# Order of the step matrix's turns, its square and the weight powers, and two moves in the attention stage

### Which function is being tuned?

```python
# layer 0: eight Euler steps of  f = alph*0.5*(adj@h - h) + h@w_eff - h + x0
h = x @ fc_in_w.T + fc_in_b
w_eff = w * clip(d, 0, 1) @ w.T
for _ in range(8):
    ax = einsum('nm,bmd->bnd', adj, h)
    h = h + dt * (alph * 0.5 * (ax - h) + h @ w_eff - h + x0)
x = layernorm(x + h)
...
# layer 2: causal attention with one head
q, k, v = split(x @ Wqkv)
y = (softmax(where(causal, q @ k.T * scale + adj, NEG)) @ v) @ Wo
x = layernorm(x + y)
# layer 3: two relu(adj @ (x @ W)) products, then LSTMs over windows
```

### What does the change do?

The turns of all four rows come directly behind the first weight power. The first two row blocks of the square are formed side by side, column block by column block, each waiting only for its own block; the second weight power stands behind the first group of eight products, the third behind the second group. ScalarE copies the powers out at other places of its order, and one power has another PSUM bank. In the attention stage TensorE's value products of the second sample stand before the second sample's scores, where they stood between the two samples' turns, and VectorE makes the first sample's low part between the two halves of the second sample's statistics, where it came behind both.

```diff
-        POWERBANK, ... = (6, 6, 6, 1), ...
+        POWERBANK, ... = (6, 6, 3, 1), ...
...
 # ScalarE
+            def weight_power(k):
+                a, z = ((0, 1), (1, 2), (2, 4), (4, STEPS))[k]
+                act.wait_ge(s["p_pe"], k + 1)
+                copy(Wp[:, a * P:z * P], ps[:, POWERBANK[k], 0:(z - a) * P], "p_act")
             for t in range(NT):
-                if t < 3:
-                    a, z = ((0, 1), (1, 2), (2, 4))[t]
-                    act.wait_ge(s["p_pe"], t + 1)
-                    copy(Wp[:, a * P:z * P], ps[:, POWERBANK[t], 0:(z - a) * P], "p_act")
+                if t < 2:
+                    weight_power(t)
                 act.wait_ge(s["m_row"], t + 1)
                 copy(Mnh[:, t, :], Mn[:, t, :], "mn_hi")
             for t in range(NT):
                 act.wait_ge(s["m_tr"], NT * (NT - 1) + t + 1)
                 copy(Mh[:, 0, t, :], ps[:, TURNBANK[t], :], "m_hi")
-            act.wait_ge(s["p_pe"], 4)
-            copy(Wp[:, 4 * P:], ps[:, POWERBANK[3], :], "p_act")
+            weight_power(2)
...
             for t in range(NT):
                 sums = act.activation(Mn[:, t, :], Mn[:, t, :], ACT.Copy, accum_out=urow[:, 0, t:t + 1])
+                if t == 1:
+                    weight_power(3)
...
 # VectorE
-            attended_stats(1)
+            attended_stats(1, (0,))
             third_low(0)
+            attended_stats(1, (1,))
             third_input(1)
...
 # TensorE
             w_power(1)
-            m_turn(0)
+            for t in range(NT):
+                m_turn(t)
+            pe.wait_ge(s["mn_hi"], NT)
+            pe.wait_ge(s["p_act"], 2)
+            for k in range(NT):
+                pe.wait_ge(s["m_hi"], k + 1)
+                for m in range(2):
+                    m_product(1, m, 0, k)
             w_power(2)
-            m_turn(1)
-            m_turn(2)
-            m_turn(3)
+            for k in range(NT):
+                pe.wait_ge(s["mn_lo"], k + 1)
+                for m in range(2):
+                    m_product(1, m, 1, k)
             w_power(3)
-            pe.wait_ge(s["mn_hi"], NT)
-            for m in range(2):
-                m_part(1, m, 0)
-            pe.wait_ge(s["mn_lo"], NT)
-            for m in range(2):
-                m_part(1, m, 1)
-            pe.wait_ge(s["m_lo"], NT)
-            for m in range(2):
-                m_part(1, m, 2).then_inc(s["m_mm"], 1)
+            for k in range(NT):
+                pe.wait_ge(s["m_lo"], k + 1)
+                for m in range(2):
+                    mm = m_product(1, m, 2, k)
+                    if k == NT - 1:
+                        mm.then_inc(s["m_mm"], 1)
...
             scores(0, 3, NT)
+            values(1)
             pe.wait_ge(s["a_qT"], 2)
             scores(1, 0, NT)
             turn_weights(0)
-            values(1)
             turn_weights(1)
```

More of the change, by code:

```diff
@@ L341, in in_runs @@
             return p >= 2 and st > 0
-        POWERBANK, FCBANK, BIASBANK, TURNBANK = (6, 6, 6, 1), (3, 4), (1, 2), (2, 4, 7, 0)
+        POWERBANK, FCBANK, BIASBANK, TURNBANK = (6, 6, 3, 1), (3, 4), (1, 2), (2, 4, 7, 0)
         def fc_power(k):
@@ L1311, in attended, with attended_stats @@
                                              x2s[:, b, k * P:(k + 1) * P], ALU.mult, ALU.add).then_inc(s["a_y"], 1)
-            def attended_stats(b):
+            def attended_stats(b, halves=(0, 1)):
                 dve.wait_ge(s["a_y"], NT * (b + 1))
-                for half in range(2):
+                for half in halves:
                     at_ = slice(2 * half, 2 * half + 2)
@@ L1495, in m_turn, with m_product @@
                     turn(ps[:, TURNBANK[k], t * P:(t + 1) * P], Mn[:, t, k * P:(k + 1) * P]).then_inc(s["m_tr"], 1)
-            def m_part(q, m, part):
+            def m_product(q, m, part, k):
                 left, right = ((Mnh, Mh), (Mnl, Mh), (Mnh, Ml))[part]
[L1500 to L1505, removed]
+                return pe.matmul(ps[:, m_bank(q, m), :], left[:, k, m * P:(m + 1) * P], right[:, q - 1, k, :],
+                                 start=(part == k == 0), stop=(part == 2 and k == NT - 1))
             def m_power(q, m):
@@ L1513, in m_power @@
                 for part in range(3):
-                    mm = m_part(q, m, part)
+                    for k in range(NT):
+                        mm = m_product(q, m, part, k)
                 mm.then_inc(s["m_mm"], 1)
```

### What did one profiled run look like?

The page is one execution under the profiler, slowest core; times in us unless marked ns, Lnnn a source line. Parts: engine busy times, 40 slices in busy tenths (PEclk is TensorE's granted clock), DMA queues, the critical chain, the costliest instruction groups (busy, mean ns, idle before and its releaser), DMA issues.

```text
span 507.7 us, 6569 instructions; the slowest of 8 cores (506.9 to 507.7 us)
## 1 busy us (share of the span) xinstructions
PE 492.1 (97%) x2354; PEld 409.9 (81%) x2354; DVE 300.4 (59%) x815; ACT 221.0 (44%) x461; POOL 36.8 (7%) x67
## 2 busy tenths in 40 slices
PE   6999999999999999999999999999999999999995
PEld 4788999899899898898998987788875456777884
DVE  5868545454565454654545678666666457833675
ACT  5633222212162121332222414675558965357764
POOL 0000000000120000300001101100001002200004
PEclk9999999999999999999999999999999999999999
DMA  8303122202102112022000000014003000010001
GB/s 212 101 17 67 42 43 41 43 1 43 41 1 44 40 41 44 0 43 41 0 2 0 1 0 2 1 27 140 1 1 103 0 1 2 1 43 0 1 0 42
DMA packets 15344, 16.17 MB, mean 32 GB/s; under 512 B 1104, under 2 KB 10960, under 8 KB 15312
## 3 DMA queue, kind: packets, MB, share of 16 engines
q1 hardware_dynamic: 15312, 15.76, 13.2%
HBM read 14.70 MB, written 0.52 MB: 30 GB/s over the span
## 4 chain that ended last, share of the span: by engine, by line
PE 87%; DVE 6%; ACT 3%; issue 1%; DMA 1%; POOL 1%; POOLq 0%; DVEq 0%; ACTq 0%
PE banks L1474 16%; PE banks L1475 16%; PE banks L1476 16%; PE banks L1716 5%; PE banks L1606 5%; PE banks L1608 5%; PE banks L1607 5%; PE banks L1503 4%; PE banks L1871 4%; ACT wide L782 2%; PE banks L1469 1%; PE banks L1756 1%; PE banks L1815 1%; PE banks L1896 1%; DMA early<-in_first 1%
## 5 line engine op out<-in xcount | busy, mean ns | idle before, releaser
L1476 PE MATMUL banks<-Eh,Vl 128*128 128x384 f32 x192 | 64.3, 335 | 0.0
L1474 PE MATMUL banks<-Eh,Vh 128*128 128x384 f32 x192 | 64.3, 335 | 0.0
L1475 PE MATMUL banks<-El,Vh 128*128 128x384 f32 x192 | 64.2, 335 | 0.0
L1476 PE MATMUL banks<-Mh,xl 128*128 128x512 f32 x128 | 50.1, 391 | 0.0
L1474 PE MATMUL banks<-Mh,xh 128*128 128x512 f32 x128 | 50.1, 391 | 0.0
L1475 PE MATMUL banks<-Ml,xh 128*128 128x512 f32 x128 | 50.0, 391 | 0.0
L985 DVE TENSOR_TENSOR S<-banks,Cb 128x256 f32<-128x256 f32 x64 | 27.1, 423 | 37.3 <-PE banks L1476 37.3
L496 ACT ACTIVATE S2h<-S 128x512 fp32r<-128x512 f32 (+1 forms) x19 | 10.7, 565 | 80.5 <-DVE xn L987 80.5
L558 ACT ACTIVATE xn<-xn,znm,zrs 128x128 f32<-128x128 f32 x64 | 26.4, 483 | 34.6 <-DVE znm L960 34.6
L496 ACT ACTIVATE Vh<-banks 128x512 fp32r<-128x512 f32 x32 | 19.1, 597 | 45.5 <-PE banks L1476 45.5
L801 DVE TENSOR_TENSOR Vl<-banks,Vh 128x512 fp32r<-128x512 f32 x32 | 22.1, 691 | 27.7 <-ACT Vh L496 27.7
(11 more groups left out here) (256 smaller groups left out, 1055.0 us busy)
## 6 DMA issues: line engine op xcount, KB each, us to landing
xs<-in_x SPq DMA_DIRECT2D x16, 256.0 KB, 2.7
xsT<-in_xT SPq DMA_DIRECT2D x16, 256.0 KB, 4.3
LW<-in_lw SPq DMA_DIRECT2D x4, 512.0 KB, 7.7
adj_rows<-in_adj SPq DMA_DIRECT2D x4, 256.0 KB, 4.6
adjT<-in_adjT SPq DMA_DIRECT2D x1, 1024.0 KB, 8.0
adjm<-in_adj SPq DMA_DIRECT2D x1, 1024.0 KB, 6.8
spare<-xn SPq DMA_DIRECT2D x16, 32.0 KB, 1.9
early<-in_later SPq DMA_DIRECT2D x1, 384.0 KB, 8.5
```

The lines of the kernel that those rows point to most:

```text
L1474: pe.matmul(dst, lh, rh, start=(k == 0), stop=False)
L1475: pe.matmul(dst, lh, rl, start=False, stop=False)
L1476: mm = pe.matmul(dst, ll, rh, start=False, stop=(k == len(pairs) - 1))
```

### How long did it take before?

| | us |
|---|---|
| time, median of 3 runs (510.77 to 511.36) | 511.13 |
| profiled execution, its own time | 510.31 |
| its span, slowest of 8 cores (506.9 to 507.7) | 507.7 |
| TensorE (PE) busy | 492.1 (97%) |
| VectorE (DVE) busy | 300.4 (59%) |
| ScalarE (ACT) busy | 221.0 (44%) |
| chain that ended last: TensorE, VectorE, ScalarE | 87%, 6%, 3% |

### What did the forecast say?

The prediction took TensorE, busy for 97% of the span, to bound the kernel: 511.1 us plus 0.5 lost at the start minus 0.9 won in the attention stage gave 510.7 us, range 509.8 to 511.9.

### Did it help?

The kernel needs nearly the same time, 0.20% more.

The changed kernel takes 511.44 us (median of 22 runs, 510.27 to 512.9) against 510.63 us for the kernel before in the same comparison (median of 22 runs; 510.47 us without three of 532 to 576 us, which the ratio leaves out): a ratio of 1.0020, 95% interval 1.0014 to 1.0026. It is slower by about 1 us, where a gain of 0.4 us was forecast.

What follows compares the result with a forecast made beforehand.

Steps and rivals of the forecast that it cites:

- the late rise of TensorE's rate: Start: the emptied gap might keep TensorE at the lower pace 3 us longer, losing 1.5 us, to 512.3 us; slower had 0.13.
- the attention stage's win: Attention stage: moved value products and earlier low part shorten two TensorE waits, winning 0.4 and 0.5 us, one after the other.
- the moved powers cost more than block order wins: Start: block order wins 1.1 us, both powers behind the products cost 1.5 us; with slow first products, 0.5 us lost.
- the turns could not follow each other faster: Start: after the first row's turns the next wait for VectorE to finish the row, at 7.71 us, leaving the gap empty.
- the wait of 0.47 us: Attention stage: TensorE's wait for ScalarE, filled by the second sample's value products; win taken as 0.4 us.
- the wait of 0.57 us: Attention stage: TensorE's wait for VectorE, shortened by the earlier low part; win taken as 0.5 us.

### Why the prediction missed

The changed kernel is 0.2% slower (511.44 us, ratio 1.0020 to the kernel before, 1.0014 to 1.0026), because its start costs the slowest of the eight cores about 1.4 us and its attention stage wins only 0.35 us. The forecast was 0.5 us lost against 0.9 us won. The time lay within the forecast range, 509.8 to 511.9 us, but on the other side of no change. Two steps failed: the late rise of TensorE's rate stood outside the sum, as an unlikely case, and the attention stage's win was put at more than twice its size. "Span" below is a core's time from its first to its last instruction.

- *That the moved powers cost more than block order wins, 0.5 us net:* right in the net, with both terms smaller than forecast. With the emptied gap behind the first turns filled by unused products, so that the full rate came early, the changed start cost 0.57 us of mean span with the new attention stage and 0.65 us with the old one. On most cores of those two kernels the last of the first eight products starts 0.39 us behind ScalarE's last copy, before 1.09 us (1.41 us on the core that the forecast read): 0.7 us won, where 1.1 us were forecast. From there to the first Euler product it takes 14.54 us, before 13.21: 1.3 us for the two powers, where 1.5 us were forecast. In their old places they cost less, since most of their work stood in waits for VectorE's rows and ScalarE's copies: with both back there and the square kept in block order, the mean span was 0.94 us shorter than with the powers behind the products and the gap filled, and 0.37 us shorter than with the old start altogether. So block order is a gain, and the powers' new places undo it.
- *That the turns could not follow each other faster:* right on most cores. In the changed kernel's profile the second row's turns wait for VectorE on five of the eight cores (0.58 us on the slowest); on three cores the row was ready and they follow at once.
- *That TensorE's clock was only the way to the other side, at 512.3 us, with a chance of 0.13 for slower:* this step failed in its weight. The place behind the first turns was left empty, and on the slowest core the first eight products of the square then started 0.43 us apart, that is at the lower of the two clock levels (1.2 GHz), where the later ones start 0.227 us apart (2.4 GHz). The trace's first record of the full clock stands at 14.89 us on that core, and at 8.78 to 11.55 us on the cores of the kernel before. Two unused products of the identity in the gap, of the second power's size, brought it to 8.06 to 10.94 us, and took 1.1 us off the slowest of eight cores (509.1 to 508.0 us by spans) and only 0.4 us off the mean; with the old attention stage they took 0.9 us off the slowest of eight, and the time fell from 520.52 to 519.89 us, though the intervals of those two times overlap.

  How long a core stays slow differs from core to core and from run to run, and the slowest of eight counts: only 21 of the changed kernel's 176 spans are 509.0 us or longer, but 15 of its 22 executions have at least one such core (of the kernel before 1 of 16 executions at the same clock). On such a core the last of the first eight products started 1.80 us behind ScalarE's last copy, 1.4 us later than with the gap filled. So the price for a slow core, 1.5 us, was about right, and the chance was not: the forecast read one core's trace and gave as a rare case what some core has in most executions.

  Which core stays slow does not follow the length of its gap: a core with a gap of 1.54 us was at the full clock at 11.33 us, and one whose gaps between the turns came to 0.15 us only at 14.62 us (in the kernel with the changed start and the old attention stage). That the missing work delays the rate is shown by putting work there; why it hits one core and not another stays open. (Two small slips: 510.7 and 1.5 us make 512.2 us; and the turns start 0.21 us apart at the lower pace and 0.11 us at the higher, where the forecast read 0.20 and 0.125.)
- *That the attention stage wins 0.4 and 0.5 us, one after the other:* wrong in size; 0.35 us in all. The value products do fill the wait of 0.47 us, but the end of the weights' turns is then waited for at VectorE's copies (0.27 us), and only 0.19 us remain at the next product. The earlier low part does take away the wait of 0.57 us, 0.7 us at the place itself, but 0.5 us come back at once: what TensorE needs next is the second sample's high part, and the rows that it is made from begin 2.68 us behind the first high-part product as before, because VectorE still makes them behind all of the statistics and the low part. So TensorE waits 0.25 us there instead. The forecast priced the wait that went, and not the input behind it, which came no sooner.

The Trainium skill's page "TensorE: Matmul & The Clock Gate" (Part 1: The HAM clock gate) says that the array's default state is throttled and that activity releases it. This trace agrees: the products start 0.43 us apart before the rise and 0.227 us apart behind it, and unused work in the gap brings the rise forward.

The main cause of the measured loss on the slowest core is thus the late rise of the rate that the second power's empty place brings, worth 0.9 to 1.1 us by spans; the powers' places behind the products, less what block order wins, give another 0.6 us in the mean (0.3 to 0.8 us on the slowest core), and the attention stage takes back 0.35 us. The shares of the slowest core come from spans of several runs and are known to some tenths of a microsecond.

### What carries over to other kernels?

Work that stood in a wait did two things at the start of this kernel: it cost little time, and it brought TensorE sooner to its full rate; before such work is moved, look at what then fills its place. Where the slowest of several cores sets the time, read the spread over the cores as well as one core's rows: a delay that 12% of the spans had was in 15 of 22 executions on some core. A wait that is closed by moving work earlier is worth only what the next input allows: look when the input behind it is ready before the gain is booked.

### What did the runs show of the hardware?

Four matrix instructions of unused work (0.85 us of TensorE's time at half rate) shortened the span of the slowest of eight cores by 0.9 to 1.1 us, and the time by 0.6 us in the medians (520.52 to 519.89 us), by letting the following ones run at full rate. The view of the granted clock gives 1.00 in a stretch in which the products took about twice their later time, because the trace has no clock record there; the rise has to be read from the first record (14.89 us on the slowest core) or from the distance of like instructions (0.43 us, then 0.227 us).
